# Tile 1's shifted sources: copied by transfers on two queues instead of selected by matmuls

**Profiler page.** How to read it: one execution, slowest core, us unless ns; L and a number is a source line. 1 busy time by engine, 2 the same in 40 slices (tenths; PEclk the granted TensorE clock), 3 DMA queues, 4 the chain that set the end, 5 groups by cost and what they waited for, 6 DMA issues and landing times.

```text
span 422.9 us, 9446 instructions
## 1 busy us (share of the span) xinstructions
PE 407.8 (96%) x4072; PEld 381.8 (90%) x4072; DVE 191.8 (45%) x264; ACT 143.2 (34%) x191; POOL 256.4 (61%) x232
## 2 busy tenths in 40 slices
PE   3999999998999999999999999999999999999987
PEld 1675898898999999999999999999989999999977
DVE  1397671562437433580447351761467251735000
ACT  2554155304432343332432443233424242202222
POOL 5777787777778777887778777877787000000000
PEclk9987999999999999999999999999999999999999
DMA  7952532461265314461255216451355015420000
GB/s 237 376 218 62 163 98 34 106 182 36 35 169 143 94 23 134 109 176 15 56 144 158 76 23 162 111 145 21 87 118 166 3 17 171 127 55 2 2 2 0
DMA packets 36224, 42.85 MB, mean 101 GB/s; under 512 B 23294, under 2 KB 27109, under 8 KB 36054
## 3 DMA queue, kind: packets, MB, share of 16 engines
q1 hardware_dynamic: 28246, 38.95, 32.2%
q0 software_dynamic: 7296, 1.88, 4.6%
q10 hardware_dynamic: 640, 1.42, 1.0%
HBM read 13.62 MB, written 0.00 MB: 32 GB/s over the span
## 4 chain that ended last, share of the span: by engine, by line
PE 70%; POOL 18%; issue 6%; DMA 2%; SPq 2%; ACT 1%; DVE 1%; POOLq 0%
PE h1t_ps L714 37%; POOL rows_sb L337 18%; PE top_ps L759 14%; PE gram_ps L749 7%; PE work_ps L813 3%; PE top_ps L776 3%; PE work_ps L832 2%; SPq L252 2%; PE top_ps L769 1%; PE top_ps L768 1%; DMA source_sb<-x_sb 1%; PE top_ps L783 1%; DVE prods L570 1%; DMA rows_sb<-tbl,ids_sb 1%; DMA ids_sb<-ids 1%
## 5 line engine op out<-in xcount | busy, mean ns | idle before, releaser
L337 POOL DMA_INDIRECT rows_sb<-tbl,ids_sb x228 | 256.2, 1124 | 71.9 <-issue 69.2
L714 PE MATMUL h1t_ps<-w_sb,prods 117*128 117x128 f32 x1736 | 212.0, 277 | 0.2
L714 PEld LDWEIGHTS h1t_ps<-w_sb,prods 117*128 117x128 f32 x1736 | 200.8, 191 | 5.7 <-issue 3.1
L570 DVE TENSOR_TENSOR prods<-source_sb,x_sb 117x512 f32<-117x512 f32 x64 | 59.9, 954 | 77.9 <-DMA source_sb<-x_sb 43.0
L759 PE MATMUL top_ps<-gram,w_sb 128*128 128x128 f32 x624 | 71.1, 275 | 1.4 <-ACT gram L370 1.4
L759 PEld LDWEIGHTS top_ps<-gram,w_sb 128*128 128x128 f32 x624 | 70.3, 192 | 1.5 <-ACT gram L370 1.5
L570 DVE TENSOR_TENSOR prods<-source_sb 117x1024 f32<-117x1024 f32 x64 | 58.2, 950 | 0.0
L370 ACT ACTIVATE gram<-gram_ps 128x1280 f32<-128x1280 f32 x32 | 39.6, 1238 | 52.6 <-PE gram_ps L749 52.6
L359 ACT ACTIVATE h1t_sb<-h1t_ps 128x512 f32<-128x512 f32 x31 | 18.5, 597 | 92.7 <-PE h1t_ps L714 86.7
L749 PE MATMUL gram_ps<-spread,h1t_sb 32*128 32x80 f32 x1024 | 36.3, 278 | 1.4 <-ACT h1t_sb L359 1.4
L392 ACT ACTIVATE thrice_sb<-rows_sb 128x1584 f32<-128x1584 f32 (+1 forms) x16 | 29.3, 1832 | 21.6 <-DMA rows_sb<-tbl,ids_sb 19.4
(11 more groups left out here) (73 smaller groups left out, 241.3 us busy)
## 6 DMA issues: line engine op xcount, KB each, us to landing
source_sb<-x_sb SPq DMA_DIRECT2D x154, 156.0 KB
rows_sb<-tbl,ids_sb POOLq DMA_INDIRECT x228
hot_near<-hot_ids SPq DMA_DIRECT2D x6, 512.0 KB, 5.1
w_sb<-w SPq DMA_DIRECT2D x1, 2496.0 KB, 18.7
apart_sb<-thrice_sb SPq DMA_DIRECT2D x112, 19.5 KB
source_sb<-x_sb SPq DMA_DIRECT2D x22, 78.0 KB
prods<-hot_ids SPq DMA_DIRECT2D x2, 640.0 KB, 8.1
prods<-hot_ids SPq DMA_DIRECT2D x2, 512.0 KB, 10.1
```

The source lines that it names most:

```text
L337: pool.indirect_dma_start(rows_sb[t % 2][:, f, :], None, tables[f], bass.IndirectOffsetOnAxis(ap=ids_sb[:, t, f:f + 1], axis=0))\
L570: dve.tensor_tensor(to[0:ROWS, k:k + many, :], part[0:ROWS, low:low + many, :], one.to_broadcast([ROWS, many, CHUNK]), ALU.mult).then_inc( ...
L714: last = pe.matmul(h1t_ps[n % 2][:, g, :], at, w0_sb[0:rows_of(k), k, :], start=(k == 0), stop=(k == NP - 1))
```

**Starting point.**

| what | us |
|---|---|
| median of 3 runs | 432.02 (428.97 to 436.87) |
| profiled execution, its own time | 424.68 |
| its span in the trace | 422.9 |
| TensorE matmul busy | 407.8 (96%) |
| TensorE weight load busy | 381.8 (90%) |
| GpSimd busy | 256.4 (61%) |
| VectorE busy | 191.8 (45%) |
| ScalarE busy | 143.2 (34%) |

**Task.**

```python
e = jnp.stack([tbl_0[ids[:, 0]], ..., tbl_38[ids[:, 38]]], axis=1)   # (1024, 39, 16)
x0 = h = e
outs = []
for W in (W0, W1):                     # (128, 39*39, 1) and (128, 39*128, 1)
    Wr = W[:, :, 0].reshape(Hout, 39, Hk)
    h = jnp.einsum('bfd,bqd,hfq->bhd', x0, h, Wr)
    outs.append(h)
z = jnp.sum(jnp.concatenate(outs, axis=1), axis=2)                   # (1024, 256)
h = jnp.concatenate([z, dense_ctx], axis=1)
h = jnp.maximum(h @ W_top1 + b_top1, 0.0)
h = jnp.maximum(h @ W_top2 + b_top2, 0.0)
y = h @ W_top3
```

**Modification.** The selection of tile 1 is dropped on TensorE and ScalarE. Tile 1's first half (both its chunks) comes by eleven full-size transfers: j = 1 and 2 (six) from SyncE's queue, j = 3 and 4 (five) from ScalarE's queue. SyncE issues the second part of `apart_sb` behind tile 1's first-half sources instead of ahead of them. Chunk 4's products wait for the transfers, chunk 5's for nothing new.

```diff
+        def by_act(t, h, j):
+            return t == 1 and h == 0 and j >= SOURCES - 1
+
+        def source_rows(t, h, j, g):
+            shift = (SHIFTS[g][j] if j < SOURCES else LAST[g])
+            half = slice(COLS // 2 * h, COLS // 2 * (h + 1))
+            return source_sb[F * g:F * (g + 1), h, j - 1, :], x_sb[t % 2][READ[shift]:READ[shift] + F, half]
...
             def bring_sources(t, h):
                 sp.wait_ge(turned_copied, LOTS * (t + 1))
...
                 for j in range(1, SOURCES):
                     for g in range(3):
-                        bring_source(t, h, j, g, SHIFTS[g][j])
+                        if not by_act(t, h, j):
+                            bring_source(t, h, j, g)
                 for g in range(2):
-                    bring_source(t, h, SOURCES, g, LAST[g])
+                    if not by_act(t, h, SOURCES):
+                        bring_source(t, h, SOURCES, g)
...
                 if t >= 1:
                     bring_apart(t, 0)
-                if t == 1:
-                    bring_apart(t, 1)
-                if t < HOT_EARLY:
-                    bring_seconds(t)
+                if t == 0:
+                    bring_seconds()
                 else:
                     bring_sources(t, 0)
-                if t > 1:
                     bring_apart(t, 1)
                 bring_sources(t, 1)
...
+            def bring_shares(t):
+                act.wait_ge(turned_copied, LOTS * (t + 1))
+                act.wait_ge(multiplied, STEPS * (CHUNKS * (t - 1) + 2))
+                for j in range(1, SOURCES + 1):
+                    for g in range(3 if j < SOURCES else 2):
+                        if by_act(t, 0, j):
+                            to, of = source_rows(t, 0, j, g)
+                            act.dma_start(to, of).then_inc(source_loaded[0][1 if j < SOURCES else 2], 16)
...
                 if n == 3:
-                    for j in range(1, SOURCES + 1):
-                        copy_selected(1, j)
+                    bring_shares(1)
...
-                        if c == 0 and t < HOT_EARLY:
-                            dve.wait_ge(selected_copied, SOURCES * t + (1, 3, 4)[load])
-                        elif c % 2 == 0 or t < HOT_EARLY:
+                        if n == 0:
+                            dve.wait_ge(selected_copied, (1, 3, 4)[load])
+                        elif c % 2 == 0 or n == 1:
                             dve.wait_ge(source_loaded[h][load], 16 * LOADS[load] * (t + 1))
...
-                if n == CHUNKS:
-                    pe.wait_ge(selected_copied, SOURCES * 2)
...
-                    if n == 3 and slot < 3:
-                        if slot == 1:
-                            pe.wait_ge(turned_copied, LOTS * 2)
-                        for j in (2 * slot - 1, 2 * slot):
-                            if slot == 2:
-                                pe.wait_ge(selected_copied, SOURCES + j - 2)
-                            select_source(1, j)
```

More of the change, by code:

```diff
@@ L159, in build @@
         second_turned_ps = [work_ps[:, :], top_ps[:, :]] * 2
-        selected_ps = [first_turned_ps, second_turned_ps]
         first_ids_loaded = [sem(f"first_ids_loaded{t}") for t in range(HOT_EARLY)]
@@ L248, in load_hot_ids, with bring_source @@
                   .then_inc(hot_ids_loaded[t % 2], 16)
[L250 to L254, removed]
+            def bring_source(t, h, j, g):
+                to, of = source_rows(t, h, j, g)
+                sp.dma_start(to, of).then_inc(source_loaded[h][0 if j == 1 else 1 if j < SOURCES else 2], 16)
             def bring_second(t, j, g, shift):
@@ L260, in bring_second, with bring_seconds @@
                   .then_inc(source_loaded[0][0 if j == 1 else 1 if j < SOURCES else 2], 16)
[L262 to L265, removed]
+            def bring_seconds():
+                sp.wait_ge(turned_copied, LOTS)
                 for j in range(1, SOURCES):
                     for g in range(3):
-                        bring_second(t, j, g, SHIFTS[g][j])
+                        bring_second(0, j, g, SHIFTS[g][j])
                 for g in range(2):
-                    bring_second(t, SOURCES, g, LAST[g])
+                    bring_second(0, SOURCES, g, LAST[g])
             def bring_sources(t, h):
@@ L393, in triple_part, with copy_selected @@
                                once.to_broadcast([BT, D, 3, high - low]), ACT.Copy).then_inc(rows_tripled, 1)
[L395 to L399, removed]
+            def copy_selected(j):
+                act.wait_ge(selected, j)
                 rows = ROWS if j < SOURCES else LAST_ROWS
-                act.activation(source_sb[0:rows, 0, j - 1, 0:CHUNK], selected_ps[t][j - 1][0:rows, :], ACT.Copy)\
+                act.activation(source_sb[0:rows, 0, j - 1, 0:CHUNK], first_turned_ps[j - 1][0:rows, :], ACT.Copy)\
                    .then_inc(selected_copied, 1)
@@ L487, in _ @@
             for j in range(1, SOURCES + 1):
-                copy_selected(0, j)
+                copy_selected(j)
             act.wait_ge(top_loaded, 16 * 4)
@@ L732, in first_layer1, with select_source @@
                 last.then_inc(h1t_ready, 1)
-            def select_source(t, j):
+            def select_source(j):
                 rows = ROWS if j < SOURCES else LAST_ROWS
-                pe.matmul(selected_ps[t][j - 1][0:rows, :], select_sb[:, j - 1, 0:rows], x_sb[t][0:F, 0:CHUNK],
+                pe.matmul(first_turned_ps[j - 1][0:rows, :], select_sb[:, j - 1, 0:rows], x_sb[0][0:F, 0:CHUNK],
                           start=True, stop=True).then_inc(selected, 1)
@@ L882, in _ @@
             for j in range(1, SOURCES + 1):
-                select_source(0, j)
+                select_source(j)
             pe.wait_ge(w0_ready, 2)
```

**Estimate beforehand.** GpSimd's gathers bound the kernel until 105 us, the tensor engine after. Products 1.0 to 3.2 us later, less 1.1 us slack, move the end by 0 to 2.1 us, taken as 1.0: 433.0 us, range 428.5 to 437.5.

**After the run.** The kernel now needs 2.0% more time.

| | kernel before | changed kernel |
|---|---|---|
| median, us | 430.5 (428.25 to 436.87, 4 runs) | 437.4 (436.5 to 437.75, 4 runs) |
| ratio, 95% interval | 1 | 1.0203 (1.0163 to 1.0243) |
| profiled execution, span, us | 422.9 | 435.6 |
| mean granted clock of that execution | 0.988 | 0.969 |

The kernel became slower by about 2% (1.6% to 2.4%). The medians count every execution, the ratio only the fast ones, so it is not the quotient of the two medians. In the changed kernel the code has moved: line L413 is the copy into `x_sb`, L261 and L424 are the source transfers issued by SyncE and ScalarE, L294 the `apart_sb` transfers, L581 VectorE's products, L725 `layer1`, L760 `sum_d`, L770 `layer2`.

What follows compares the result with a forecast made beforehand.

Steps and rivals of the forecast that it cites:

- the 3.8 us of selection matmuls: Tile 1's first chunk: four removed matmuls, about 3.8 us of the tensor engine, become waiting, since chunk 4 waits for VectorE's products.
- an issue takes about 0.83 us: Tile 1's eleven transfers: SyncE needs 0.83 us per issue, its six out at 75.9 us, ScalarE's five about the same time.
- a transfer of this size took 4.54 us where such transfers crowd: Tile 1's sources: 4.54 us or perhaps half to land, so chunk 4's second product starts 1.0 to 3.2 us later.
- the fall of the clock: Ahead of chunk 4: some 4 us idle, then half speed for 6 us costs 3 us on top of 2, end at 437.
- the slack of 1.10 us: Tensor engine's wait for GpSimd's gathers feeding tile 2, at 105 us: the first 1.1 us of an earlier loss are free.
- The second half chunk: Tile 1, in the same transfers: comes earlier, where nothing on the tensor engine waits for it; no size given.

**Why the prediction was wrong.**

The main cause of the slower time is that the change made chunk 4, the first 512 columns of tile 1, wait for transfers of 156 KB each, eleven issued at once, where it had waited for four small copies out of TensorE's result banks. Those 1.76 MB passed the DMA engines at about 200 GB/s, so that the second product of chunk 4 started 12.0 us after its data were there to be copied (the end of the last copy into `x_sb`), instead of 6.25 us. The tensor engine ran out of work for some 9 us, and its granted clock then fell to 0.50 for the next stretch of work. The first makes up 5.3 us, the second 4.3 us of the 9.6 us that the traces differ by there: with matmuls on W0 put into the wait, whose results nobody reads, the clock stayed at 1.00 and `layer2` of the first tile started 23.23 us after the copy, against 17.92 us in the kernel before and 27.53 us in the changed one.

The forecast was 433.0 us, no change that counts, with a chance of 0.05 for a loss of over 2%; measured were 437.4 us. That this lies just inside the stated range of 428.5 to 437.5 is luck: the range came from the spread of the kernel before, while the forecast's sum gave a loss of 0 to 2.1 us. Point by point:

- Right: that the 3.8 us of selection matmuls taken from TensorE would only become waiting, because VectorE's products end last there. TensorE gained nothing.
- Right in the main: that an issue takes about 0.83 us and both queues end at about the same time. SyncE's first five issues took 0.74 to 0.82 us and its sixth began 4.05 us after the first; the queues ended at 80.8 and 81.5 us. Some issues took longer, above all the last of each queue with 2.76 and 2.67 us, so the queues were through 6.8 and 7.5 us after the first issue and not 5.0.
- Wrong, the step that failed: "a transfer of this size took 4.54 us where such transfers crowd", added to the end of six issues, hence a second product 1.0 to 3.2 us later. The 4.54 us came from a steady tile, where one queue issues eleven such transfers over 9.4 us, and it was taken as the price of a transfer however fast the others are issued ahead of it. In that tile the second product started 11.3 us after the copy, and with all eleven transfers of tile 1 issued by SyncE alone it was 11.0 us, of which the last landing took 4.34 us. Issuing on two queues brought the last needed issue forward, to 4.05 us after the first, but the landing then took 7.92 us, and the product came 5.8 us later than in the kernel before. What counts is the bytes in flight ahead of the transfer that is waited for: with half the bytes and the same issues the product came 0.7 us later.
- Wrong in weight: the fall of the clock was named as the strongest way to a slower kernel, at 3 us for 6 us of half speed, with an end at 437, which is where the time ended. Its condition, an idle tensor engine, was already in the forecast's own sum, since 3.8 us of matmuls were to "become waiting". Even the transfers of half the size, which made it wait only some 4 us, brought the clock down to 0.50 for about 10 us. It belonged into the likeliest case. Its price was 4.3 us. The row named for it, 0.50 from 38 to 40 us, shows a TensorE busy with selection matmuls for 2.00 of 2.00 us, and not an idle one. That its end of 437 was met is in part luck, since its parts, 3 us for the clock and 2 us for the wait, measured 4.3 and 5.3 us.
- Half right: the slack of 1.10 us, TensorE's wait for the gathers ahead of tile 2, was there and was used up: from `layer2` of tile 0 to that of tile 1 the changed kernel took 46.59 us instead of 47.91. (With half the bytes and the clock held up by W0 matmuls, a wait of 1.07 us for the gathers is seen there again.) But it gave no gain in the end: from `layer2` of tile 0 to the end both traces take the same 334 us, as two later steps from one `layer2` to the next took 47.4 us instead of 46.6 and 46.9; why stays open.
- The second half chunk did come in the same transfers, and nothing on TensorE had been waiting for it; it was dead weight in the transfers that chunk 4 waited for. Left out (chunk 5 then uses tile 0's sources), the time went from 437.4 to 429.7 us, and with the clock held up as well to 428.9 us. Neither can be told from the kernel before.

The Trainium skill, "TensorE: Matmul & The Clock Gate", section "What's actually happening", says that the throttled state is the default and that activity releases it. The runs agree where TensorE idled (1.00 to 0.50) and where it was kept on W0 matmuls (1.00 throughout); with nine selection matmuls back to back in the same place the clock fell all the same, to 0.60 and then 0.50.

Not all of the 12.7 us between the two traces belongs to the change. The last copy into `x_sb` ended 3.05 us later in the changed kernel's trace, after a stretch at a clock of 0.53 that the trace of the kernel before does not have; seven of eight other runs with the change in them did not have it either. How much of this is in the median of 437.4 us stays open, since one execution was traced.

**What to carry to other kernels.**

When a matmul is replaced by transfers, add up the bytes that are issued together and divide by the rate that the windows show under load, or read the whole time from the first issue to the landing that is waited for where the same group is already brought (11.3 us here). The landing time of the last transfer alone is no price: for the same group it was 4.34 us from one queue and 7.92 us from two. Bring first, and alone, the part that the next consumer needs. And when a sum says that TensorE's removed work turns into waiting, look up what the granted clock did after other idle stretches of the same trace, and put the stretch behind it at half speed into the likeliest case.

**What the runs showed of the hardware.**

- The DMA engines moved 193 to 207 GB/s at a DMA share of 0.72 to 0.76 while eleven transfers from one set of 39 partitions to another were under way.
- Single issues are held up under that load: the last of SyncE's six took 2.76 us and the last of ScalarE's five 2.67 us, against 0.74 and 0.77 us with half the bytes. SyncE's first five took 0.74 to 0.82 us in both.
- The same group of transfers made the second product wait about as long from one queue (11.0 us) as from two (12.0 us): the last landing took 4.34 us behind slower issuing and 7.92 us behind faster.
- The clock fell while selection matmuls (39x512) ran back to back, with TensorE busy 4.00 of 4.00 us and its weight loads 1.36 us, and held at 1.00 with 117x128 matmuls in the same place, weight loads busy 4.00 of 4.00 us. What of the two forms makes the difference was not tried.
